# Layer norm with eight buffers of x and four banks of transposes, first jobs in pieces between them, and statistics of the other rows by VectorE

## The diff under test

The buffers of x in the first stage go from six to eight (the two new ones later serve as `xr`), the PSUM banks of transposes from two to four. The identity matrix is loaded first, the constants after the eighth piece of x; the centring of the centroids moves from ahead of the first tile to behind the first and second tile's statistics. VectorE copies tile t-1 out of PSUM before the last two small instructions of tile t's statistics. TensorE scores tile t-1 before tile t's transposes, and the first head's jobs are cut into pieces of eight matmuls, one behind each of the first three quarters of a tile. For the other rows, the squares, their sums and the eight matmuls a tile with `ones` go; VectorE's `bn_stats` takes mean and variance from a second, row-major fp32 copy of those rows (`x_rows`), loaded on SyncE's queue in pieces of 128 x 1024 into two buffers.

```diff
 x_cent = nc.dram_tensor("x_cent", [56, 128, NKC * 128], F32, kind="ExternalInput").ap()
+x_rows = nc.dram_tensor("x_rows", [56, 128, DM], F32, kind="ExternalInput").ap()
...
         b.xc = sb(f"xc{i}", [128, NKC * 128], BF16, e)
-        b.sq = [sb(f"sq{i}_{s}", [128, 1024], BF16, e) for s in range(2)]
+        b.xr = [sb(f"xr{i}_{s}", [128, 1024], F32, e) for s in range(2)]
         b.ccv = sb(f"ccen{i}", [128, NKC * (NCL + 1)], BF16, e)[:].rearrange("p (k c) -> p k c", k=NKC)
-        b.part = sb(f"part{i}", [128, 512], F32, e)
-        b.p_hi = sb(f"p_hi{i}", [128, 512], BF16, e)
-        b.p_lo = sb(f"p_lo{i}", [128, 512], BF16, e)
...
-        b.xh = [sb(f"xh{r.p}_{s}", [128, 1024], F32, e) for s in range(6)]
+        b.xh = [sb(f"xh{r.p}_{s}", [128, 1024], F32, e) for s in range(6)] + b.xr
...
     g_ps = [ps(f"g_ps{s}", [128, 512], F32) for s in range(2)]
+    with contextlib.ExitStack() as e:
+        t_ps = [ps(f"t_ps{s}", [128, 1024], BF16, e) for s in range(2)]
...
     with contextlib.ExitStack() as e:
-        t_ps = [ps(f"t_ps{s}", [128, 1024], BF16, e) for s in range(2)]
+        t_ps += [ps(f"t_ps{s}", [128, 1024], BF16, e) for s in range(2, 4)]
...
     c_mm = sem("c_mm")
+    q_ld = [sem(f"q_ld{s}") for s in range(2)]
     c_sq = sem("c_sq")
-    c_hl = sem("c_hl")
-    c_ms = sem("c_ms")
-    c_pt = sem("c_pt")
...
     def sync_program(sp, r, b):
+        sp.dma_start(out=ident[:], in_=ident_in).then_inc(s_const, 16)
         for n in range(4 * r.nt):
-            if n >= 6:
-                sp.wait_ge(l_nrm, n - 5)
-            sp.dma_start(out=b.xh[n % 6][:],
-                         in_=x_ln[n // 4, :, n % 4 * 1024:(n % 4 + 1) * 1024]).then_inc(l_ld[n % 6], 16)
+            if n >= 8:
+                sp.wait_ge(l_nrm, n - 7)
+            sp.dma_start(out=b.xh[n % 8][:],
+                         in_=x_ln[n // 4, :, n % 4 * 1024:(n % 4 + 1) * 1024]).then_inc(l_ld[n % 8], 16)
...
                 sp.dma_start(out=cstage[:], in_=cent_t).then_inc(s_cent, 16)
-                sp.dma_start(out=ident[:], in_=ident_in).then_inc(s_const, 16)
+            if n == 7:
...
+        def load_rows(n0, n1):
...
+            for n in range(n0, min(n1, 4 * r.nct)):
+                if n >= 2:
+                    sp.wait_ge(c_sq, n - 1)
+                sp.dma_start(out=b.xr[n % 2][:],
+                             in_=x_rows[n // 4, :, n % 4 * 1024:(n % 4 + 1) * 1024]).then_inc(q_ld[n % 2], 16)
...
+            load_rows(8 * a + 2, 8 * a + 6)
             for c in range(r.na):
+                if c == r.na - 1:
+                    load_rows(8 * a + 6, 8 * a + 10)
...
+        sp.wait_ge(l_nrm, 4 * r.nt)
+        load_rows(0, 2)
...
                 po.wait_ge(c_mm, len(r.scored) + c)
-                po.wait_ge(c_sq, 4 * c)
...
+        po.wait_ge(l_nrm, 2)
...
         for kc in range(NKC):
-            ins = pe.matmul(o_ps[0][:, 0:NCL], ones[:], b.ccv[:, kc, 0:NCL],
+            ins = pe.matmul(g_ps[0][:, 0:NCL], ones[:], b.ccv[:, kc, 0:NCL],
...
-        def first_jobs(g):
...
+        def first_job(i):
...
+            g, w, q = i // 8, i // 4 % 2, i % 4
             t0, n = r.groups[g]
-            for w in range(2):
-                for q in range(4):
-                    gemm(2 * g + w, w, q, rows(t0), n, g == 0, g == r.nv - 1)
+            gemm(2 * g + w, w, q, rows(t0), n, g == 0, g == r.nv - 1)
+            if q == 2 and w == 1 and g < r.nv - 1:
+                vtrans(0, g)
...
             pe.wait_ge(l_ev, 4 * (t + 1))
-            if e % 4 == 0 and e >= 8:
-                pe.wait_ge(c_in, e // 4 - 1)
+            if e % 4 == 0 and e > 0:
+                pe.wait_ge(c_in, e // 4)
...
+        done = 0
         for t in range(r.nt):
+            if t == 1:
+                pe.wait_ge(c_rdy, 1)
+            if t > 0:
+                own_scores(t - 1)
...
                 pe.wait_ge(l_nrm, n + 1)
-                if n >= 2:
-                    pe.wait_ge(l_ev, n - 1)
+                if n >= 4:
+                    pe.wait_ge(l_ev, n - 3)
                 for j in range(8):
-                    ins = pe.transpose(t_ps[n % 2][:, j * 128:(j + 1) * 128],
+                    ins = pe.transpose(t_ps[n % 4][:, j * 128:(j + 1) * 128],
...
                 ins.then_inc(l_tr, 1)
-            if t == 0:
-                pe.wait_ge(c_rdy, 1)
-            else:
-                own_scores(t - 1)
-            for g, (t0, n) in enumerate(r.groups):
-                if t == t0 + n:
-                    if g > 0:
-                        vtrans(0, g - 1)
-                    first_jobs(g)
...
+                if q < 3 and sum(r.groups[done // 8]) <= t:
+                    first_job(done)
+                    done += 1
...
             own_scores(e)
-        vtrans(0, r.nv - 2)
-        first_jobs(r.nv - 1)
+        for i in range(8 * r.nv - 8, 8 * r.nv):
+            first_job(i)
...
             for kc in range(4 * s, 4 * s + 4):
-                ins = pe.matmul(c_ps[:, c0:c0 + NCL + 1], b.xcv[:, kc, :], b.ccv[:, kc, :],
+                ins = pe.matmul(c_ps[:, c0:c0 + NCL], b.xcv[:, kc, :], b.ccv[:, kc, 0:NCL],
...
-        def squares(c):
-            pe.wait_ge(c_hl, 2 * c + 2)
-            c0 = c % 2 * 256 + NCL + 1
-            for q in range(8):
-                p = b.p_hi if q < 4 else b.p_lo
-                ins = pe.matmul(c_ps[:, c0:c0 + 1], p[:, q % 4 * 128:(q % 4 + 1) * 128], ones[:, 0:1],
-                                start=(q == 0), stop=(q == 7), skip_group_check=True)
-            ins.then_inc(c_ms, 1)
...
                         scores(c, s - s0)
-                    if s == s0 + 9:
-                        squares(c)
...
         dv.memset(ormax[:], 0.0)
-        dv.memset(b.ccv[:, :, NCL:NCL + 1], 1.0 / DM)
         dv.memset(b.vb[0][:, :, 128:129], 1.0).then_inc(v_one, 1)
-        dv.wait_ge(s_cent, 16)
-        dv.tensor_copy(b.ccv[:, :, 0:NCL], csv).then_inc(c_bf, 1)
-        dv.wait_ge(c_sum, 1)
-        dv.tensor_scalar(negs[:], o_ps[0][:, 0:NCL], -1.0 / DM, None, ALU.mult).then_inc(c_neg, 1)
-        dv.wait_ge(c_neg, 1)
-        dv.tensor_tensor(b.ccv[:, :, 0:NCL], csv, negs[:].unsqueeze(1).to_broadcast([128, NKC, NCL]),
-                         ALU.add).then_inc(c_rdy, 1)
-        dv.wait_ge(s_const, 16 * 8)
-        dv.tensor_scalar(bq128[:], battn[:, 0:32], 1.0 / 128.0, None, ALU.mult)
-        dv.tensor_copy(asg_f[:], asg_i[:])
+        def centre():
...
+            dv.wait_ge(c_sum, 1)
+            dv.tensor_scalar(negs[:], g_ps[0][:, 0:NCL], -1.0 / DM, None, ALU.mult).then_inc(c_neg, 1)
+            dv.wait_ge(c_neg, 1)
+            dv.tensor_tensor(b.ccv[:, :, 0:NCL], csv, negs[:].unsqueeze(1).to_broadcast([128, NKC, NCL]),
+                             ALU.add).then_inc(c_rdy, 1)
+            dv.wait_ge(s_const, 16 * 8)
+            dv.tensor_scalar(bq128[:], battn[:, 0:32], 1.0 / 128.0, None, ALU.mult)
+            dv.tensor_copy(asg_f[:], asg_i[:])
...
                 n = 4 * t + q
-                dv.wait_ge(l_ld[n % 6], 16 * (n // 6 + 1))
+                dv.wait_ge(l_ld[n % 8], 16 * (n // 8 + 1))
...
                     ins = dv.bn_stats(bnst[:, (2 * q + c) * 6:(2 * q + c + 1) * 6],
-                                      b.xh[n % 6][:, c * 512:(c + 1) * 512])
+                                      b.xh[n % 8][:, c * 512:(c + 1) * 512])
...
             dv.bn_aggr(st[:, 0:2], bnst[:]).then_inc(l_var, 1)
+            if t == 1:
+                centre()
+            if t >= 5 and t % 4 == 1:
+                own_in(t // 4 - 1)
+            if t > 0:
+                evict(t - 1)
...
                                     ALU.mult, ALU.mult).then_inc(l_sc, 1)
-            if t > 0:
-                evict(t - 1)
-            if t >= 5 and t % 4 == 1:
-                own_in(t // 4 - 1)
+            if t == 0:
+                dv.wait_ge(s_cent, 16)
+                dv.tensor_copy(b.ccv[:, :, 0:NCL], csv).then_inc(c_bf, 1)
...
                 hits(t // 4 - 1)
-            for g, (t0, n) in enumerate(r.groups[1:]):
-                if t == t0 + n + 1:
+            for g, (t0, n) in enumerate(r.groups):
+                if t == t0 + n + 3:
...
             dv.wait_ge(c_mm, len(r.scored) + c + 1)
-            dv.wait_ge(c_ms, c + 1)
-            dv.tensor_copy(draw[:, j * NCL:(j + 1) * NCL], c_ps[:, c0:c0 + NCL])
-            dv.tensor_copy(cst[:, 4 + 2 * j:6 + 2 * j], c_ps[:, c0 + NCL:c0 + NCL + 2]).then_inc(c_rd, 1)
...
-        def sums(c, q):
...
-            dv.wait_ge(c_sq, 4 * c + q + 1)
-            dv.reduce_sum(b.part[:, q * 128:(q + 1) * 128], b.sq[q % 2][:].rearrange("p (k t) -> p t k", k=8),
-                          axis=AX.X).then_inc(c_pt, 1)
+            dv.tensor_copy(draw[:, j * NCL:(j + 1) * NCL], c_ps[:, c0:c0 + NCL]).then_inc(c_rd, 1)
...
+        def stats(c, q):
...
+            n = 4 * c + q
+            dv.wait_ge(q_ld[n % 2], 16 * (n // 2 + 1))
+            if q == 0 and c > 0:
+                dv.wait_ge(c_var, c)
+            for k in range(2):
```

(47 more changed lines are left out.)

## The program it belongs to

```python
def reference(x, w_attn, b_attn, w_proj, b_proj, weight, bias, centroids, assignments):
    xn = _layernorm(x)                                  # x is 4 x 2048 x 4096
    # attention: 32 heads of 128, causal, ALiBi slopes
    q, k, v = split(xn @ w_attn + b_attn)
    o = softmax(q @ k.T / 128 + slopes * rel, causal) @ v
    attn = o @ w_proj + b_proj
    # layer with clusters: which rows and which outputs are used
    dots = softmax(xn @ centroids.T / 0.1)              # 64 centroids, all 8192 rows
    hits = dots > 0.01
    query_sel = any(hits, axis=1)                       # per row
    cluster_sel = any(hits, axis=0)                     # over the rows of the whole batch
    ffn = where(query_sel[:, None] & cluster_sel[assignments][None, :], xn @ weight.T + bias, 0)
    return x + attn + ffn
```

## Where the time went without the edit

| | |
|---|---|
| time, three runs | 3399.35, 3438.75 and 4013.58 us, median 3438.75 |
| profiled execution: its own time | 3390.84 us |
| its span, by core | 3389.0 us on core 7 (shown); role 1 3376.3 to 3389.0, role 0 3276.5 to 3278.9 |
| busy over the span, core 7 | TensorE 3241.2, ScalarE 1131.9, VectorE 894.0, GpSimd 363.5 us |
| TensorE busy, 50 to 250 us | 122.4 of 200 us, granted clock 0.72 to 0.83 |
| TensorE busy, 300 to 2400 us | 99% and more, granted clock 1.00 |
| transfers | 294.4 MB, mean 87 GB/s; hardware queue (q1) 72.2 MB at 6.6% of the DMA engines; DMA busy share 0.67 in the first 50 us, 0.43 to 0.44 from 400 to 2000 us |

### Profiler output for the unedited kernel

One profiled execution on the slowest core, in us unless ns is written; L12 is line 12 of the kernel. 1 busy time (PEld: TensorE's weight loads), 2 busy tenths in 40 slices (PEclk: granted clock), 3 DMA queues, 4 the chain that ended last, 5 costly groups with the idle time before them and its releaser, 6 DMA issues.

```text
span 3389.0 us, 62070 instructions; the slowest of 8 cores (3276.5 to 3389.0 us)
## 1 busy us (share of the span) xinstructions
PE 3241.2 (96%) x23587; PEld 2005.9 (59%) x23587; DVE 894.0 (26%) x1638; ACT 1131.9 (33%) x2128; POOL 363.5 (11%) x692
## 2 busy tenths in 40 slices
PE   1679999999999999999999999999999989999999
PEld 1456666666666666666666666665665656666665
DVE  4652323332323233332333332201000011111111
ACT  2444445454444343333444343332222320000000
POOL 0000100000100000101000001000000011122211
PEclk9789999999999999999999999999999999999999
DMA  6445443344444444444434444222233478888876
GB/s 177 151 125 90 70 73 66 65 66 77 69 77 66 65 66 70 80 72 74 69 65 65 70 75 75 44 41 41 44 51 52 99 131 139 143 139 139 139 140 116
DMA packets 141334, 294.40 MB, mean 87 GB/s; under 512 B 16368, under 2 KB 44656, under 8 KB 134768
## 3 DMA queue, kind: packets, MB, share of 16 engines
q0 software_dynamic: 99072, 218.15, 42.2%
q1 hardware_dynamic: 41968, 72.19, 6.6%
HBM read 489.70 MB, written 18.68 MB: 150 GB/s over the span
## 4 chain that ended last, share of the span: by engine, by line
PE 89%; DVE 4%; DMA 3%; issue 2%; ACT 1%; SPq 1%; DVEq 0%; ACTq 0%; POOL 0%; POOLq 0%
PE g_ps L524 78%; PE o_ps L613 4%; PE s_ps L594 4%; DVE part L823 1%; PE c_ps L635 1%; DMA xh<-x_ln 1%; DVE bnst L781 1%; DMA xres<-xoT 1%; PE mt_ps L537 1%; ACT sq L1082 1%; SPq L382 1%; DMA cstage<-cent_t 1%; PE t_ps L567 0%; DMA w_b<-w_all 0%; ACT xc L1033 0%
## 5 line engine op out<-in xcount | busy, mean ns | idle before, releaser
L1062 ACT ACTIVATE eb<-s_ps,btab 128x128 bf16<-128x128 f32 (+2 forms) x1348 | 581.7, 465 | 906.0 <-PE s_ps L594 793.3
L524 PE MATMUL g_ps<-xn_hi,w_a 128*128 128x384 bf16 x4992 | 855.7, 327 | 0.0
L524 PEld LDWEIGHTS g_ps<-xn_hi,w_a 128*128 128x128 bf16 x4992 | 479.1, 98 | 299.8 <-issue 3.4
L524 PE MATMUL g_ps<-xn_lo,w_a 128*128 128x384 bf16 (+1 forms) x3072 | 614.0, 344 | 0.0
L524 PE MATMUL g_ps<-xn_lo,w_b 128*128 128x384 bf16 (+1 forms) x3072 | 612.1, 344 | 0.6 <-DMA w_b<-w_all 0.6
L823 DVE TENSOR_REDUCE part<-sq 128x128 f32<-128x1024 bf16 x192 | 368.4, 1919 | 714.7 <-ACT sq L1082 714.7
L524 PE MATMUL g_ps<-xn_hi,w_b 128*128 128x384 bf16 x3200 | 556.3, 326 | 0.0
L524 PEld LDWEIGHTS g_ps<-xn_hi,w_b 128*128 128x128 bf16 x3200 | 302.3, 98 | 181.1
L524 PEld LDWEIGHTS g_ps<-xn_lo,w_b 128*128 128x128 bf16 x3072 | 284.1, 98 | 204.5 <-issue 1.0
L524 PEld LDWEIGHTS g_ps<-xn_lo,w_a 128*128 128x128 bf16 x3072 | 284.5, 98 | 203.7 <-issue 2.1
L613 PE MATMUL o_ps<-vb,eb 128*128 128x129 bf16 x2592 | 302.5, 220 | 16.4 <-DVE eb L859 15.2
(11 more groups left out here) (94 smaller groups left out, 1398.0 us busy)
## 6 DMA issues: line engine op xcount, KB each, us to landing
w_a<-w_all POOLq DMA_DIRECT2D x320, 256.0 KB, 6.1
w_b<-w_all POOLq DMA_DIRECT2D x320, 256.0 KB, 6.2
xc<-x_cent POOLq DMA_DIRECT2D x48, 1024.0 KB, 8.5
xh<-x_ln SPq DMA_DIRECT2D x64, 512.0 KB, 6.0
xres<-xoT SPq DMA_DIRECT2D x64, 192.0 KB, 5.1
outT<-fb SPq DMA_DIRECT2D x64, 192.0 KB, 3.4
ofm_st<-on SPq DMA_DIRECT2D x62, 96.0 KB, 6.0
ofm<-ofm_st SPq DMA_DIRECT2D x7, 768.0 KB, 18.7
```

What stands on the lines that cost most here:

```text
L524: ins = pe.matmul(g_ps[jb % 2][:, 0:128 * n], wring[t % 2][:, kc * 128:(kc + 1) * 128], src[:, kc, c0:c0 + 128 * n], start=(kc == 0), stop ...
L1062: ins = ac.activation(b.eb[m % 4][:, e0:e1], s_ps[m % 2][:, e0:e1], AF.Exp, bias=btab[a % 2][:, col:col + 1], scale=1.0)
```

## On the chip

New time over old: 0.9707, so faster.

The changed kernel takes 3312.17 us (median of four runs, 3311.18 to 3313.21). Its ratio to the kernel before is 0.9707, 95% interval 0.9645 to 0.9769: faster. The profiled executions, 3390.84 and 3313.21 us, differ by 77.6 us or 2.3%; the unprofiled runs of before that the first comparison had (3399.35 to 3438.75 us) were slower than those beside the experiments (3382 to 3392 us), so the first comparison shows a larger gain, 2.9%. The 2.3% is the better estimate. In some executions the cores of a die have a lower granted clock and take longer; such times are left out of the medians, ranges and ratios given here.

The account below looks back on a forecast made before the run. VectorE's work was taken to bound first-stage tiles, TensorE everything from 300 us on. 3399 less 40 (first stage), 22.5 (matmuls with ones) and 2.5 (waits) gave 3334 us, 3295 to 3375 in 8 of 10 cases.

Parts of the forecast that it names:

- Faster by over 2%: Whole kernel: the outcome of a time more than 2% shorter than before, given a chance of 0.45.
- within 2%: Whole kernel: the outcome of a time at most 2% from the kernel before, given a chance of 0.51.
- the start of the sum: Whole kernel: 3399 us for the kernel before, from which the forecast gains were subtracted.
- The steady stretch: From 300 us on: TensorE busy over 99%, so only its own work counts; 376 matmuls with ones go, 22.5 us.
- 2.5 us of waits: From 300 us on: TensorE's waits that go with the matmuls with ones, put at 2 to 3 us.
- VectorE's sums were hidden: From 300 us on: squares and sums leaving ScalarE and VectorE were hidden behind TensorE, so removing them gains nothing.
- the prediction's way to a longer time: Extra fp32 rows crowd weight loads; TensorE waits some 1.5 us for each of 96 weight tiles, about 3475 us.
- The first stage: Up to the last group's first jobs: they begin at about 202 instead of 242 us, 40 us won.
- 11 us a tile: First stage: pace after the first tile's transposes, against about 12.4 us a tile before.
- the 16 of the start: First stage: first tile's transposes at about 28 us, held by the constants; before, the first tile was normalised at 43.
- VectorE's own work bounds a tile, near 10 us: First stage: eight statistics and four copies make 8.2 us, near 10 with small instructions and scores.
- Blocks and banks: First stage: four banks spare VectorE waits between copies; no block of 64 matmuls (10 to 15 us) separates tiles.

## Review

### Why the prediction was nearly right in time and wrong in what made it up

**The time.** 3334 us was forecast, 3312 us measured; the range of 3295 to 3375 holds it. "Faster by over 2%" was given slightly less than "within 2%", and faster it was. Of the 22 us of difference some 13 are gain: 65 us were forecast, 77.6 won between the profiled executions. The rest lies in the start of the sum, 3399 us, the fastest of three unprofiled runs, where the same kernel took 3391 us under the profiler and 3382 to 3392 us later.

**The main cause** is the first stage, 55 of the 77 us, and in it the two additional buffers of x, which the prediction gave no term: without them the changed kernel takes 38 us more. The other 22 us came from the statistics of the other rows.

**The steady stretch: right in its sum, by luck.** The prediction took 22.5 us off for the matmuls with a column of ones that leave TensorE (376 in the window that it read), and 2.5 us of waits, 25 us in all; the work that leaves ScalarE and VectorE was to be hidden. From the first scores of the other rows to the selection of clusters the changed kernel takes 2004.8 us and the one before 2026.8, 22.0 us less; with the first stage changed and the old statistics kept, it took 2026.5. So the cause is the statistics, but the parts are others. A piece of the kernel before in order of time (start us, us, what) shows both:

```profile
288.46 0.69 DVE L831 TENSOR_TENSOR p_lo<-part,p_hi 128x512 bf16<-128x512 f32 x1
...
288.82 0.28 PE L613 MATMUL o_ps<-vb,eb 128*128 128x129 bf16 x2
289.07 0.35 DVE L859 TENSOR_TENSOR eb<-eb,tri 128x128 bf16<-128x128 bf16 x2
...
289.44 0.22 PE L613 MATMUL o_ps<-vb,eb 128*128 128x129 bf16 x1 [0.34 <-DVE eb L859]
289.56 0.24 PE L645 MATMUL c_ps<-ones,p_hi 128*128 128x1 bf16 x4
...
289.66 0.24 PE L645 MATMUL c_ps<-ones,p_lo 128*128 128x1 bf16 x4
289.76 0.48 PE L524 MATMUL g_ps<-xn_hi,w_b 128*128 128x384 bf16 x2
```

The eight matmuls with ones begin at 289.56 and the next matmul at 289.76: 25 ns each, 9.7 us for all 384 from start to start. The busy time that the prediction read, 60 ns each, holds for every group of four also the modelled end of the last one, which the next matmuls overlap; this term was over twice too large. The scores' matmuls, 64 instead of 65 columns wide, gave another 1.2 us. The remaining 11 us were waits, forecast at 2.5: once in each of the 24 iterations with scores TensorE's matmuls `o_ps` waited 0.3 to 0.6 us for `eb`, the masked exponentials, which VectorE made late behind `part`, `p_hi` and `p_lo`, the old sums. Only 5.0 us of this are idle time; the rest lies under the modelled ends of the matmuls before. In the changed kernel no matmul of that stretch waits. So the failed step here is that VectorE's sums were hidden: they cost half of what was won.

The 100 MB of fp32 rows were the prediction's way to a longer time (3475 us, by weights that come late). They raised the DMA busy share from 0.43 to 0.62 in the steady stretch, and their queue's share of the engines over the whole span from 6.6% to 17.1%, a little more than the 9% forecast. TensorE never waited for them there. Right behind the first stage they probably did cost about 3 us: TensorE stood idle for weights for 2.2 to 2.9 us, and without these rows for at most 0.4. With the slower first stage of six buffers it was at most 0.7 us even with the rows.

**The first stage: the term that was mis-sized.** 40 us were forecast and 57 measured at the last group's first job (185 instead of 242 us), 55 at the first scores. The failed step is the pace of "11 us a tile" and what it was put down to: four banks, and no block of matmuls between tiles. Counted as the prediction counts, 16 tiles from the first transposes to the last group's first job, the pace was 12.4 us before and is 9.5 us. That is 46 us won where about 24 were forecast (40 less the 16 of the start); the start gave only 11 us (32.9 instead of 28 us, held by the constants as forecast). Each part was taken out of the changed kernel by itself:

| taken back | last transposes later by | time |
|---|---|---|
| eight buffers of x to six | 43.3 us | 3349.9 us |
| pieces to blocks of 64 matmuls | 7.8 us | 3323.7 us |
| four banks to two | 8.1 us | 3319 us |
| copies behind the small instructions | 7.1 us | 3318.6 us |
| new start to old | 7.9 us | 6 to 8 us more, by the end of cores 4 to 7 |

**The two additional buffers of x win much only together with the rest.** With six buffers the changed kernel takes 3350 us, 38 us more than with eight: a tile's last quarters can be loaded only once ScalarE has normalised the first two of the tile before, so about 5 us of transfer, the statistics and the copies stand between ScalarE's work on one tile and on the next, and VectorE waited 69.8 us for x. Put into the kernel before by themselves, the same buffers brought 14 us of the stage (last transposes 226.1 instead of 239.8 us), because there a second cycle of 9.7 us was right behind: VectorE's statistics, then copies that had to wait for each other's banks. And all the other parts with six buffers brought 14 us as well (225.9 us; core by core 14 to 17), all of it from the start, which came 14 to 16 us earlier: from the first to the last transposes that kernel takes 197.5 us, and the kernel before 195.5. With the buffers alone it is 181.9 us, with everything 149.7. So the parts that speed up VectorE's cycle gave nothing to the pace while the loads held it, and the buffers gave 14 us while VectorE's cycle held it; both together gave 46 us. A tile without jobs takes 9.7 to 11.9 us before, 11.7 with six buffers in the changed kernel and 7.9 with eight. That it is no shorter with six may be due to the new order, in which the copies lie in the cycle of loads; this was not tried by itself.

The kernel before showed this, but not in the row that the prediction read. The group of statistics had only 12.3 us of idle time, 12.2 of it ended by x; the chain of waits in the same 300 us had the loads of x at 14.3%, about 43 us. An instruction's idle time counts only the last remainder of a wait; the chain counts the whole transfer that the tile could not do without. Neither is a gain by itself: 14 us came when only the buffers were changed.

**"VectorE's own work bounds a tile, near 10 us": too large, and true only of some tiles.** Eight statistics and four copies were summed at their mean durations, 0.68 and 0.69 us. But durations of one engine overlap: 128 statistics keep it busy for 78.7 us, 0.615 us each, eight in a row take 4.84 us, and four copies in a row 2.42. That makes 7.3 us and not 8.2. In a tile without jobs VectorE is indeed the bound, but at 7.9 us: it is busy for 7.7 of them. The Trainium skill, "Perfetto Trace Analysis", section "Optimizing Scalar/DVE Operations", says that an instruction's profiled latency contains a write acknowledgement which overlaps with the next instruction; this trace agrees, 0.679 us of duration against 0.615 us of busy time for each. Where jobs lie between the transposes VectorE is not the only bound: with half of the statistics taken out, 39 us of its time (64 at 0.604), the stage ended only 6.6 us earlier and the kernel took 3310.5 instead of 3312.2 us. There the chain of waits of the changed kernel (start us, us, what) runs through ScalarE's first quarter, transposes and pieces in turn on TensorE, and the copies:

```profile
112.39 1.25 ACT xc L1036
...
113.88 0.61 PE t_ps L587 x8
114.49 1.30 PE g_ps L538 x8
115.79 0.45 PE t_ps L587 x8
116.24 1.30 PE g_ps L538 x8
117.54 0.46 PE t_ps L587 x8
...
118.22 1.57 DVE xn_lo L750 x3
...
120.01 0.68 DVE xn_lo L750
```

**Blocks and banks: right in sign, and too small for the whole.** They alone were to give the better pace. Undoing them costs 8 us of the stage each (11.5 and 7 us of time). The first block made its tile 6 us longer than the pieces do (19.1 against 13.0 us), and the three later ones together cost no more than that.

**What stays open.** The five effects add to 74 us where the stage won 57; how the overlap divides was not tried, nor were the scores ahead of the transposes by themselves. The granted clock from 50 to 250 us also rose, from between 0.72 and 0.83 to between 0.83 and 1.00, while TensorE was busy for 35 to 47 us in every 50 instead of 20 to 36; what that gave to the stage was not separated. Why the old sums had VectorE late by 0.3 to 0.6 us is read from the order of its instructions, and no run changed that order alone.

### What to carry to other kernels

When a ring of buffers feeds a chain of engines, write down which instruction frees the buffer that the next tile's last piece needs, and sum the whole cycle: transfer, statistics, what stands between them in program order, and the consumer. If it is near the engine's own cycle, a change to either alone brings little, and both together bring much; so test a bundle by taking its parts out of the new kernel and by putting them alone into the old one. For an engine's bound take busy time divided by count, not the mean duration, and for short matmuls the distance from start to start. An engine that is far from full can still hold up one that is full, where a long list of its work stands ahead of what the other needs.

### What the runs showed of the hardware that was not expected

The start of the changed kernel is slow for another reason than before. Once two pieces are normalised, both weight tiles of the first head are loaded beside the next pieces of x; from 20 to 60 us the DMA engines are busy throughout (busy share 1.03 from 33 to 57 us, 255 GB/s), and pieces of x that else land in 6 us take up to 14.4 us, a wait on the chain. The transfers of that stretch (queue: packets, MB, share of 16 engines; issues: count, KB each, median us to landing):

```profile
q1 hardware_dynamic: 3415, 9.45, 69.5%
q0 software_dynamic: 1152, 2.10, 33.0%
...
w_a<-w_all POOLq DMA_DIRECT2D x4, 256.0 KB, 13.0
w_b<-w_all POOLq DMA_DIRECT2D x4, 256.0 KB, 18.0
xr<-x_ln SPq DMA_DIRECT2D x2, 512.0 KB, 13.7
```

The weights' queue moves 2.1 MB as written in bf16 and takes a third of the engines, the x queue 9.5 MB and two thirds. The Trainium skill, "DMA: Bandwidth & Descriptors", section "Queues, rings and completion order", says that each DMA engine takes turns between the queues that have work, by packets; the longer landing of x beside the weights agrees with that, though no run here moved the weights by themselves. With the weights loaded from the start, beside the first four pieces and the centroids, the tiles that followed took 6.2 to 7.9 us.

A matmul with one column and a new stationary operand took 25 ns from start to start at a granted clock of 1.00 (9.7 us for 384), though its profiled duration is 163 ns and the group's busy time 60 ns each (11.3 us for 188). What 384 of them gave back, 22.0 us, is no measure of their cost: 11 us of it were waits for VectorE.
